# Another order of loads and of engine calls in an RWKV block with an int8 product on eight cores

### Which function is being tuned?

```
xn  = layernorm(x)
xa  = ln(xn) * g1 + b1;      xp = shift(xa)               # by one token
k   = (xa*rk + xp*(1-rk)) @ Wk.T;   v, r likewise with rv, Wv and rr, Wr
wkv = scan over tokens with carry (aa, bb, pp):
        p  = max(pp, u+k);  y = (exp(pp-p)*aa + exp(u+k-p)*v) / (exp(pp-p) + exp(u+k-p))
        p2 = max(pp+w, w+k);  aa = exp(pp+w-p2)*aa + exp(w+k-p2)*v
        bb = exp(pp+w-p2) + exp(w+k-p2);  pp = p2 + log(bb)
x1  = xn + sigmoid(r) * wkv
xb  = ln(x1) * g2 + b2;      xpb = shift(xb)
kc  = square(relu((xb*crk + xpb*(1-crk)) @ Wck.T))        # 256 -> 1024
at  = x1 + sigmoid((xb*crr + xpb*(1-crr)) @ Wcr.T) * (kc @ Wcv.T)
ff  = int8(xn / s_l) @ int8(rhs / s_r) * s_l * s_r        # s: largest magnitude / 127
out = x + at + ff
```

### What does the change do?

The load of tiles 2 and 3 is cut in two. The loads are issued in another order, and the call lists of GpSimd, ScalarE, VectorE and TensorE are put in another order. No function's body and no instruction's size is changed. The lists' beginnings are shown in full up to where they differ most, then the parts around the first gate and around the weight copies.

```diff
-X_LOADS = [(0, 1), (1, 2), (2, 4), (4, 6), (6, 8)]
+X_LOADS = [(0, 1), (1, 2), (2, 3), (3, 4), (4, 6), (6, 8)]
             load(wk_s[:], weights(wk), wk_in)
+            load_x(1)
             load(wv_s[:], weights(wv), wv_in)
-            load_x(1)
             load_x(2)
+            load_x(3)
+            load(h_x[:], x[PRE * W - 1:PRE * W, :], h_in)
+            load(seam_s[:], seam, seam_in)
+            load_x(4)
+            load(wck_land[:], weights(wck), wck_in)
+            load(wr_s[:], weights(wr), wr_in)
+            load_x(5)
+            load(wcv_s[:], weights(wcv), wcv_in)
             load(rhs_s[:], weights(rhs), rhs_in)
-            load(seam_s[:], seam, seam_in)
-            load(h_x[:], x[PRE * W - 1:PRE * W, :], h_in)
-            load(wck_land[:], weights(wck), wck_in)
-            load_x(3)
-            load(wr_s[:], weights(wr), wr_in)
-            load(wcv_s[:], weights(wcv), wcv_in)
             load(wcr_s[:], weights(wcr), wcr_in)
-            load_x(4)
...
# GpSimd
             root_1(3)
+            root_1(4)
             log_ratio(0)
             halo_root(0)
             wck_to_low(0)
             wck_to_low(1)
-            root_1(4)
             root_1(5)
             log_ratio(1)
-            wck_to_low(2)
...
             halo_root(1)
+            wck_to_low(2)
+            wck_to_low(3)
             log_ratio(5)
-            wck_to_low(3)
-            wcv_to_low(0)
...
# ScalarE
             logs_and_exps()
+            mixed_value()
             mixed_key()
-            mixed_value()
             evac_xa(1)
+            rise_0(0)
+            fall_0(0)
+            exp_rise_0(0)
+            exp_fall_0(0)
             evac_xa(2)
-            fall_0(0)
-            rise_0(0)
-            exp_fall_0(0)
-            exp_rise_0(0)
-            wck_to_high(0)
             log_sum(0)
             evac_xa(3)
+            wck_to_high(0)
...
+            exp_fall(4)
+            wck_to_high(2)
             evac_xa(7)
-            exp_fall(4)
             exps_and_tanhs()
             gate_r(0)
             gate_u(0)
+            exp_rise_0(5)
+            wcv_to_high(0)
+            exp_fall_0(5)
+            wcv_to_high(1)
             outer_norm(0)
+            wck_to_high(3)
             logs_and_exps()
             log_sum(5)
-            outer_norm(1)
-            wck_to_high(3)
...
# VectorE
             variances_1(0)
+            norm_1(0)
             first_consts()
-            norm_1(0)
             evac_first()
             stats_1(1)
-            key_in(0)
             moments_1(1)
             variances_1(1)
+            key_in(0)
             value_in(0)
             stats_1(2)
-            norm_1(1)
             moments_1(2)
             variances_1(2)
+            norm_1(1)
             stats_1(3)
-            halo_stats()
             norm_1(2)
-            moments_1(3)
             running_max(0)
             log_ratio_0(0)
+            stats_1(4)
+            moments_1(3)
...
# TensorE
             turn_1(0)
             key(0)
             turn_1(1)
+            value(0)
             turn_1(2)
-            value(0)
+            key(1)
             turn_1(3)
-            key(1)
             key(2)
-            key(3)
             value(1)
             turn_1(4)
-            halo_receptance()
+            key(3)
+            key(4)
             value(2)
             turn_1(5)
-            key(4)
             value(3)
+            halo_receptance()
+            key(5)
...
```

More of the change, by code:

```diff
@@ L368, in _ @@
             log_ratio(7)
+            wcv_to_low(2)
             add_x(0)
@@ L378, in _ @@
             add_x(2)
+            add_x1(1)
             add_x1(2)
@@ L573, in _ @@
             logs_and_exps()
+            mixed_value()
             mixed_key()
-            mixed_value()
             evac_xa(1)
+            rise_0(0)
+            fall_0(0)
+            exp_rise_0(0)
+            exp_fall_0(0)
             evac_xa(2)
-            fall_0(0)
-            rise_0(0)
-            exp_fall_0(0)
-            exp_rise_0(0)
-            wck_to_high(0)
             log_sum(0)
             evac_xa(3)
-            mixed_receptance()
[L586 to L597, removed]
+            wck_to_high(0)
+            rise_0(1)
+            rise(0)
+            fall(0)
+            fall_0(1)
+            inner_norm(0)
+            wck_to_high(1)
+            exp_fall(0)
+            exp_rise(0)
+            exp_rise_0(1)
+            exp_fall_0(1)
+            evac_xa(4)
+            mixed_receptance()
             rise_0(2)
             log_sum(1)
-            inner_norm(1)
+            fall_0(2)
+            exp_rise_0(2)
             exp_fall_0(2)
-            evac_xa(4)
-            exp_rise_0(2)
             fall(1)
@@ L606, in _ @@
             exp_fall(1)
+            log_sum(2)
             exp_rise(1)
-            log_sum(2)
+            inner_norm(1)
+            fall_0(3)
             rise_0(3)
-            fall_0(3)
+            exp_fall_0(3)
             exp_rise_0(3)
-            exp_fall_0(3)
-            inner_norm(2)
             fall(2)
             rise(2)
-            log_sum(3)
             evac_xa(5)
             exp_rise(2)
+            log_sum(3)
+            rise_0(4)
             exp_fall(2)
-            rise_0(4)
             fall_0(4)
@@ L623, in _ @@
             exp_fall_0(4)
-            halo_exps()
-            evac_xa(6)
+            inner_norm(2)
+            rise(3)
             fall(3)
-            rise(3)
             log_sum(4)
             exp_rise(3)
+            halo_exps()
             exp_fall(3)
+            evac_xa(6)
             inner_norm(3)
+            rise(4)
+            rise_0(5)
+            fall(4)
+            exp_rise(4)
             fall_0(5)
[L633 to L638, removed]
+            exp_fall(4)
+            wck_to_high(2)
             evac_xa(7)
-            exp_fall(4)
             exps_and_tanhs()
@@ L643, in _ @@
             gate_u(0)
+            exp_rise_0(5)
+            wcv_to_high(0)
+            exp_fall_0(5)
+            wcv_to_high(1)
             outer_norm(0)
+            wck_to_high(3)
             logs_and_exps()
             log_sum(5)
-            outer_norm(1)
-            wck_to_high(3)
[L649 to L653, removed]
+            rise_0(6)
             exps_and_tanhs()
             gate_r(1)
+            rise(5)
+            exp_rise(5)
             fall_0(6)
+            fall(5)
+            exp_fall(5)
+            exp_fall_0(6)
+            outer_norm(1)
+            evac_xb(0)
             outer_norm(2)
[L658 to L661, removed]
+            gate_u(1)
             exp_rise_0(6)
-            gate_u(1)
             xck_to_high(0)
@@ L671, in _ @@
             relu(0, 1)
-            wcv_to_high(2)
             square(0, 0)
             square(0, 1)
+            rise_0(7)
+            fall(6)
             rise(6)
-            exps_and_tanhs()
-            gate_r(2)
-            fall(6)
+            fall_0(7)
             exp_rise(6)
             exp_fall(6)
+            exp_fall_0(7)
             relu(0, 2)
+            relu(0, 3)
             square(0, 2)
             evac_xb(1)
-            quant(1)
-            relu(0, 3)
+            exps_and_tanhs()
+            gate_u(2)
             square(0, 3)
[L687 to L690, removed]
+            gate_r(2)
+            wcv_to_high(2)
+            exp_rise_0(7)
             xck_to_high(1)
-            exp_rise_0(7)
-            wcv_to_high(3)
             gate_c(1)
-            quant_whole(1)
             logs_and_exps()
             log_sum(7)
+            quant(1)
+            quant_whole(1)
+            fall(7)
+            rise(7)
+            outer_norm(3)
+            relu(1, 0)
+            exp_rise(7)
+            relu(1, 1)
+            square(1, 0)
+            exp_fall(7)
+            square(1, 1)
             exps_and_tanhs()
             gate_r(3)
[L700 to L707, removed]
             evac_xb(2)
             relu(1, 2)
+            relu(1, 3)
+            gate_u(3)
             square(1, 2)
-            relu(1, 3)
             square(1, 3)
-            gate_u(3)
+            wcv_to_high(3)
             xck_to_high(2)
-            gate_c(2)
-            outer_norm(3)
-            relu(2, 0)
             quant(2)
             quant_whole(2)
+            gate_c(2)
+            relu(2, 0)
             square_high(2, 0)
@@ L1194, in _ @@
-            value_in(1)
+            stats_1(5)
+            shift_1(0)
+            stats_1(6)
+            halo_stats()
+            moments_1(5)
+            value_in(1)
+            seam_xa()
+            moments_1(6)
+            halo_moments()
+            variances_1(5)
+            halo_difference()
+            halo_variance()
             running_max(2)
+            log_ratio_0(2)
             weigh(0)
-            halo_difference()
+            stats_1(7)
+            scan_s(1)
             halo_scaled()
-            log_ratio_0(2)
@@ L1200, in _ @@
-            shift_1(0)
```

(131 more changed lines are left out.)

69 lines of the change are left out of this document (26 added, 43 removed).

### What did one profiled run look like?

The page is one execution under the profiler, slowest core; times in us unless marked ns, Lnnn a source line. Parts: engine busy times, 40 slices in busy tenths (PEclk is TensorE's granted clock), DMA queues, the critical chain, the costliest instruction groups (busy, mean ns, idle before and its releaser), DMA issues.

```text
span 153.0 us, 2442 instructions; the slowest of 8 cores (141.9 to 153.0 us)
## 1 busy us (share of the span) xinstructions
PE 139.0 (91%) x768; PEld 123.0 (80%) x768; DVE 121.3 (79%) x296; ACT 113.7 (74%) x211; POOL 52.1 (34%) x57
## 2 busy tenths in 40 slices
PE   6619699999979997997899999999999999999991
PEld 6517567888868786875799888899889999999991
DVE  0579799999999999999999969819578584747343
ACT  3260679999999999998899969995374957394510
POOL 2124407756353313561209120091321702330070
PEclk9965999999999999999988888888888888888887
DMA  3799892000000000000000000000001000100101
GB/s 86 182 244 298 257 305 73 0 6 0 0 0 0 0 0 6 0 0 0 0 4 2 0 0 0 4 0 4 0 4 65 4 0 0 69 0 5 68 2 69
DMA packets 6223, 6.72 MB, mean 44 GB/s; under 512 B 577, under 2 KB 5954, under 8 KB 6210
## 3 DMA queue, kind: packets, MB, share of 16 engines
q1 hardware_dynamic: 6066, 6.44, 14.3%
q10 hardware_dynamic: 144, 0.13, 0.3%
HBM read 5.52 MB, written 1.05 MB: 43 GB/s over the span
## 4 chain that ended last, share of the span: by engine, by line
PE 62%; ACT 23%; issue 5%; DVE 4%; DMA 3%; POOL 1%; ACTq 0%; DVEq 0%; POOLq 0%
PE bank L1579 20%; PE bank L1551 17%; PE bank L1407 9%; PE bank L1534 5%; PE bank L1424 5%; ACT xa L434 5%; PE bank L1401 3%; DMA x_all<-in_x 3%; ACT nrm L519 2%; ACT em L441 2%; ACT e L465 2%; ACT ek L454 2%; ACT em L445 2%; ACT e L474 2%; ACT ek L450 2%
## 5 line engine op out<-in xcount | busy, mean ns | idle before, releaser
L323 POOL TENSOR_TENSOR dd<-dd,ls 128x512 f32<-128x512 f32 x8 | 10.2, 1276 | 27.2 <-ACT ls L459 27.2
L1551 PE MATMUL bank<-xck_h,wck_h 128*128 128x256 f32 x64 | 15.3, 324 | 0.0
L1551 PE MATMUL bank<-xck_h,wck_l 128*128 128x256 f32 x64 | 14.0, 305 | 0.0
L1551 PE MATMUL bank<-xck_l,wck_h 128*128 128x256 f32 x64 | 14.0, 305 | 0.0
L1407 PE MATMUL bank<-xk,wk_s 128*128 128x256 f32 x32 | 9.6, 453 | 3.4 <-DVE xk L865 3.1
L329 POOL TENSOR_TENSOR xn_all<-xn_all,x_all 128x512 f32<-128x512 f32 x4 | 5.1, 1279 | 21.8 <-DVE xn_all L843 21.8
L1551 PEld LDWEIGHTS bank<-xck_h,wck_h 128*128 128x128 f32 x64 | 11.7, 220 | 0.3
L434 ACT ACTIVATE xa<-bank,cols_s 128x256 f32<-128x256 f32 x14 | 7.1, 554 | 6.5 <-PE bank L1401 6.5
L928 DVE TENSOR_TENSOR_SCAN aa<-e,aa 128x256 f32<-128x256 f32 x16 | 11.7, 774 | 0.1
L553 ACT ACTIVATE nrm<-bank 128x512 f32<-128x512 f32 x16 | 9.4, 588 | 3.2 <-PE bank L1551 3.2
L1401 PE MATMUL bank<-ident,nrm 128*128 128x128 f32 x48 | 8.0, 294 | 3.8 <-ACT xa L434 2.0
(11 more groups left out here) (167 smaller groups left out, 418.6 us busy)
## 6 DMA issues: line engine op xcount, KB each, us to landing
x_all<-in_x SPq DMA_DIRECT2D x3, 512.0 KB, 10.6
x_all<-in_wck SPq DMA_DIRECT2D x1, 1024.0 KB, 11.0
wcv_s<-in_wcv SPq DMA_DIRECT2D x1, 1024.0 KB, 14.3
out<-xn_all SPq DMA_DIRECT2D x3, 256.0 KB, 2.2
wk_s<-in_wk SPq DMA_DIRECT2D x1, 256.0 KB, 5.0
wv_s<-in_wv SPq DMA_DIRECT2D x1, 256.0 KB, 6.3
x_all<-in_x SPq DMA_DIRECT2D x1, 256.0 KB, 6.7
rhs_s<-in_rhs SPq DMA_DIRECT2D x1, 256.0 KB, 9.2
```

Of the source, the lines that this page charges most:

```text
L323: pool.tensor_tensor(dd[t % RING][:], dd[t % RING][:], ls[:], ALU.subtract).then_inc(dd_ok, 1)
L1551: ins = pe.matmul(hidden_p[n % 2][:, k, :], w[:, g, o:o + P], xx[:, g, :], start=(i == 0), stop=(i == len(terms) - 1))
```

### What were the times without the change?

| | us |
|---|---|
| time, median of 3 runs | 155.06 (154.55 to 155.31) |
| the profiled execution's own time | 154.75 |
| its span, slowest core (core 1) | 153.0 |
| median span of cores 0 to 3, at granted clock 0.884 | 152.7 |
| median span of cores 4 to 7, at granted clock 0.974 | 142.4 |
| busy in the span: TensorE, VectorE, ScalarE, GpSimd | 139.0, 121.3, 113.7, 52.1 |
| last landing of the loads: slice of the 40 in which the traffic stops | 7th (to 26.8) |

### What did the forecast say?

It took VectorE, ScalarE and TensorE as bound together from 32 to 70 us, TensorE alone after 80 us, with idle time to win at the start. Sum: 155.06 - 1.3 - 0.4 = 153.4 us, range 151.4 to 155.7 us.

### What happened to the run time?

The edit saved 7.1% of the run time.

| | before | after |
|---|---|---|
| time, median of 6 runs each, us | 155.12 (154.37 to 155.80) | 144.10 (143.85 to 161.90) |
| ratio | | 0.929 (0.925 to 0.934) |
| profiled execution's own time, us | 154.75 | 144.02 |
| its span on the slowest core, us | 153.0 | 142.3 |
| busy: TensorE, VectorE, ScalarE, GpSimd, us | 139.0, 121.3, 113.7, 52.1 | 130.3, 119.3, 113.0, 52.8 |

Two runs of after, 161.9 and 161.3 us, had cores 2 and 3 at a granted clock of 0.81 to 0.83 over spans of 159.4 to 160.2 us. The ratio leaves these two out, while all six runs of before, 154.4 to 155.8 us, have the time of a kernel some of whose cores ran at the lower clock, so 0.929 compares such runs of before with runs of after that kept the full clock. The forecast was 153.4 us: the kernel became faster, but by 11.0 us instead of 1.7.

What follows compares the result with a forecast made beforehand.

Steps and rivals of the forecast that it cites:

- the tail of full TensorE: After 80 us, where TensorE alone is full: only shifted, at a clock of 0.81, with no work taken from it.
- The gap at the start: TensorE's 1.2 us stand before the third tile's eviction: filled by the first value projection, exponentials ahead of second eviction; together -1.3 us.
- Norming the first tile ahead of the constants: Before the first projection: may give the 0.29 us of issue there, counted within the start's -1.3 us.
- The first gate: Around 58 us: TensorE's 0.8 us wait should go, but VectorE has no slack there, so -0.4 us.
- The loads: Tiles three and four apart, later tiles ahead of 1 MB weights: 0, only the key weights' load showing a wait.
- The strongest way to the other side: Value projection at 3.78 us delays third tile's eviction to 21.4 us: 3 us lost, 156.4 us; slower by over 0.5%: 0.18.

### Why the forecast of the time missed

The main cause of the measured outcome is TensorE's granted clock. In the profile of the kernel before, cores 0 to 3 fell from 1.00 to 0.81 at about the time when the first product of the channel mix started, at 77 us, and stayed there to the end. They took 75.6 to 75.7 us from that product on, while cores 4 to 7, with the same instructions, took 65.8 to 65.9 us. In the profile of the kernel after no core falls, and all take 65.8 to 66.0 us there. That is 9.8 of the 11.0 us measured. The rest lies ahead of that product, which begins at 75.7 us instead of 77.0. Two of the six runs of the kernel after did fall, and took 161.3 and 161.9 us.

That this clock is the cause and not a companion was shown by comparing both kernels elsewhere. Where the kernel before kept its clock it took 145.10 us and the kernel after 143.45, ratio 0.988. Where it fell, the kernel before took 161.36 us in the median of seven runs, and the kernel after, beside it on the same chip, 143.80 us in four. Of the change it is the call lists that keep the clock. On a chip where the kernel before fell in seven runs of seven (154.10 us), the new calls with the old loads took 145.55 us and fell in none of four, and the new loads with the old calls took 154.19 us and fell in four of five. What in the call lists does it stays open. Where the fall begins at 77 us it should be something in the order up to about that time, but the new order up to 45 us alone, and from 45 us on alone, were only tried on a chip where the kernel before fell in one run of 21.

Point by point:

- The failed step is that the tail of full TensorE would be "only shifted", at a clock of 0.81 before and after. That clock was carried over to the kernel after as if it were a property of the tail. The same trace had four cores that ran the same tail at 1.00 in 9.8 us less, and the table beside it had their spans (142.4 us against 152.7). Nothing in that trace said that the kernel after would keep its clock. But both levels stood there, and the full one for the kernel after, as a case of its own, gives 155.1 - 9.8 - 1.7 = 143.6 us, within 0.5 us of the result. The forecast's range, from 151.4 us up, left it out.
- The gap at the start, forecast -1.3 us. The moves did what was said of them: the first value projection went into the 1.20 us in which TensorE had stood between two sets of transposes, it ran in 2.69 us from 15.95 us on, and ScalarE's first relu call came 1.1 us earlier (17.50 against 18.63 us). The size depended on something that the forecast did not look at, how long a core's clock stays at 0.50 at the start. From the first key projection to the first scan of sums the kernel before took 9.1 us on the two cores that were back at 1.00 by 14 us, 9.5 to 9.7 on the three that were back by 16 us, and 10.1 and 10.2 on the two that stayed near 0.50 to 19 us and longer. (The eighth, 9.3 us, was at 1.00 until about 12 us and at 0.50 then.) The kernel after took 8.6 to 8.8 us on all eight. So the gain is 0.4 us on some cores and up to 1.5 on others, and 0.7 us on the core whose chain was forecast. In the median core the first scan moved from 20.6 to 19.5 us, but some of that is chance: a kernel with the old order up to 45 us had it at 19.6 us.
- Norming the first tile ahead of the constants, forecast up to 0.29 us of that: nothing. The first key projection starts at 10.9 us in the median core in both traces.
- The first gate, forecast -0.4 us: TensorE's wait of 0.8 us for it became two of 0.4 and 0.3. From the first scan to the first hidden product it is 56.4 us before and 56.2 after, so at most 0.2 us came of it.
- The sum of these, 1.7 us, against 1.65 us measured at full clock: partly luck. The median core gained 1.05 us there (142.4 to 141.35 us). The time is that of the slowest core, which gained 1.7 (143.4 to 141.7), as in the kernel before it was mostly one with a lower mean clock, 0.96, of which the kernel after has none.
- The loads, forecast 0, from the waits of ScalarE and TensorE alone, though VectorE on the same core waited 4.7 us for x. With the load order alone changed the kernel took 0.998 of the time of before (0.996 to 1.000), so nearly nothing came of it alone. But the new calls lean on it. With the old loads VectorE waited 5.0 us for x in the median core instead of 3.85, the stretch up to the first scan took 8.8 to 10.3 us instead of 8.6 to 8.8, and the kernel took at least 1.005 (1.000 to 1.011) of the time of before, where both together gave 0.988.
- Two moves alone would do: not said, but implied by a sum that named hardly more for the start. With the value projection and the second eviction moved and nothing else, TensorE waited 3.4 us for that eviction at the fourth tile's transposes. The new order has another projection between them. And a change of order only up to 45 us, or only from there on, cost 0.7 and 0.8%.
- The strongest way to the other side was a slow value projection that holds up the third tile's transposes and eviction, 156.4 us. It did hold the transposes up, from 17.05 to 18.48 us, and the eviction from 17.72 to 19.59. But the first scan no longer stands behind that eviction, and from this scan on nothing of it is seen (56.2 us to the first hidden product, against 56.4).

The Trainium skill, in "TensorE: Matmul & The Clock Gate", "Part 1: The HAM clock gate", section "Seeing it yourself", tells of a peak-current limit that, once three cores of a die run dense matmuls, takes the whole die to 13/16 of the clock, 1.95 GHz, and holds it while the load lasts. The traces agree on the level (0.81) and on the holding (from 77 us to the end of the matmuls). They disagree on the die: in three runs of the kernel before on one chip the fallen cores were 2 and 3; 0 to 5; and 0, 1, 6 and 7, at 151.4 to 153.2 us against 141.5 to 143.3 for the others, so it goes by pairs of neighbouring cores. The same section advises to count on 1.95 GHz for sustained dense work on all cores. Here none of the eight cores of the kernel after fell in 12 of 14 runs, and in its profile every core has a clock of 1.00 from 78 to 138 us, with TensorE busy in 59.7 us or more of these 60.

### What carries over to other kernels?

When the cores of one trace differ by more than their waits explain, look at the granted clock by stretch, and price the tail at both levels before forecasting. Here the new order was worth 1.65 us at full clock, and a fall of the clock cost the kernel before 9 to 16 us. Measure on more than one chip and with the kernel before beside it each time, since the same kernel took 145.1, 154.1 and 161.4 us on three of them. Judge an order of calls as a whole: half of a good order, or its calls without its loads, was slower than the old one. And read the start on several cores: those that are back at full clock late gain or lose more than those that are back early.

### What did the runs show of the hardware?

- The granted clock has a third level between 0.50 and 1.00, at 0.81. Cores go to it in pairs (0 and 1, 2 and 3, 4 and 5, 6 and 7), one to four pairs at a time: in all 28 recorded executions with fallen cores, never a single core, and in 19 of them one pair of a die without the other. In the two profiles that show it (four cores and eight) the cores stay to the end of the matmuls. Two cores whose first hidden product starts at the same 77.0 us can differ in it.
- It can set in at different places: at 77 us, with 9.8 us lost (spans of 151 to 153 us), or near 30 us, as in the kernel with two calls moved (spans of 158.7 to 161.4 us), where core 0 had 0.94 from 28 to 32 us and 0.81 after. On one chip all fallen cores of the kernel before took 157.5 to 160.7 us, on another all took 151.4 to 153.3.
- How readily a given kernel falls differs by chip: the kernel before in 1 of 21, 1 of 11, 7 of 7 and 7 of 7 runs on four chips. The kernel after fell in 2 of 14 runs in all, both among its six runs in the table of the result, and on cores 2 and 3.
- The level of 0.50 at the start lasted longer in kernels in which TensorE stands still meanwhile. In the four profiles of kernels that leave it idle for 1.2 to 1.3 us between the second and third tile's transposes, 16 of 32 cores were at 0.50 or 0.51 all through 16 to 18 us; in the seven with the value projection in that gap, none of 56. A kernel with only that call and one eviction moved is among the seven. That the stand is the reason is argued from this, not shown.
- A stand of TensorE later on can bring 0.50 back on some cores and not on others: in a kernel that has the new order up to 45 us and the old one behind, TensorE stood for 1.1 to 1.9 us from 50 to 52 us, and three cores of eight had it between 52 and 58 us, and took 59.0 us to the first hidden product where four others, which stood as long and kept 1.00, took 58.1 to 58.2.
